# GpSimd's residual adds held until a gate chain is done, language rows made earlier, and TensorE's transposes and corrections moved forward

## The chip, the cores and the metric

The kernel runs on one core of a Trainium2 chip. The metric is device microseconds of one execution, the median of several runs; less is better.

## The reference, cut to what matters

Tokens (8 batches of 128, 512 features) pass two routed low-rank layers, and the result is added to x:

```
base   = x @ W.T                                   # layer 1 (cond); layer 2 (ffn) has W_base and a bias
logits = x @ Wr.T  (+ 5.0 * one_hot(language of the batch), layer 1 only)
topw, topi = top_k(logits, 2);  gates = softmax(topw) placed at topi       # 8 experts
h      = einsum('btd,erd->bter', x, A)             # 8 experts x rank 16 = 128 columns
y      = base + 2 * einsum('bter,bte,eor->bto', h, gates, B)
return x + layer2(layer1(x))
```

## The kernel before

The text calls the layers 0 and 1. All products are made in about full fp32 precision from two fp32r parts: a high part `hi` (copied by ScalarE) and a low part `lo` = whole - hi (subtracted by VectorE); `product` (lines 477 to 481) is three matmuls, hi x hi, lo x hi and hi x lo. PSUM has 8 banks of 128 x 512.

First TensorE multiplies the weights of both layers with each other: the A stage (lines 591 to 601, `a_done`) and the B stage (lines 603 to 611). ScalarE (`hi_a`) and VectorE (`lo_a`) split the A stage's output. Then `small_sums` gives for each of 8 token tiles the 128 columns of h and the 8 logits of both layers, copied by ScalarE to `small` (`take_small`, `small_out`).

The large product of x with the combined weights is a Strassen-like scheme: for each of two column halves u the seven block products p1 to p7 of 128 x 512 outputs, six matmuls each. P1, P5, P6 and P7 are intermediate sums; ScalarE copies each from PSUM to `terms` (`copy_term`, `term_out`), and GpSimd adds four of them per u to x in place (`add_term`, line 190, `x_plus`).

The gates of a layer (VectorE, `gates`, lines 345 to 387) are a chain of some 30 small operations: `logit` (layer 0: the small logits plus 5.0 x `lang`; layer 1: `second`, three adds of corrections in PSUM to `small`), eight maxima, `diff`, eight index searches, `hot`, then, after ScalarE's exponential (`exp_out`), `den`, a reciprocal, `pair`, `hotw`, `gate`, and two products `gated` of 128 x 512, one for each half of the tokens (`gated_done`). TensorE transposes `gated` (four 128 x 128 transposes a half, `transposes`), ScalarE takes the high part (`hi_gated`, `g_hi`) and VectorE the low part (`lo_gated`, `g_lo`). The transposed gates of layer 0 give the `corrections` to the h and logits of layer 1 (24 matmuls of 136 columns, in three groups), so layer 1's gates follow layer 0's. `lora1` and `lora2` (three matmuls of 512 columns each) add the low-rank parts of layer 0 and layer 1 to the nine final pieces in PSUM (`FINALS`), VectorE's `finish` adds bias and x, and SP stores the piece.

The order on every engine is written out by hand, and each engine works through its list strictly in order; semaphores hold an instruction until its operands are there. TensorE's order is in lines 625 to 671. The input loads are issued by SP in the order of lines 164 to 173. `BANK_T` and `CORRECTIONS` (lines 47 and 49) say which PSUM banks transposes and corrections use. GpSimd waits for nothing but `term_out` once the early sums are done.

Of the kernel before, what the change touches and what calls it, by code (L numbers as in the profile page):

```python
# [4 lines left out]
P = 128  # L5
D = 512
KC = D // P
E = 8
R = 16
ER = E * R  # L10
NB = 8
# [32 lines left out]
BANK_B = (5, 6, 0, 1, 7)  # L44
BANK_SMALL = (2, 3, 4)
BANK_C22, BANK_C12, BANK_C11, BANK_C21 = (5, 1), (6, 2), (7, 3), (0, 4)
BANK_T = (3, 4, 4, 4)

CORRECTIONS = [(3, 0, 3), (4, 3, 6), (3, 6, 8)]
BANK_LAST = 5  # L50
Q = HT // 2

# [8 lines left out]
def adaln_ffn(nc: bass.Bass, s1_d, xt_d, m1_d, m2b_d, b2_d, bias_d, ids_d, out_d):  # L61
# [3 lines left out]
    ALU = mybir.AluOpType  # L65
    ACT = mybir.ActivationFunctionType

    with ExitStack() as ctx:
# [28 lines left out]
        ids = sb("ids", [P, NB], i32)  # L97
# [12 lines left out]
        iota_i = sb("iota_i", [P, E], i32)  # L110
        iota = sb("iota", [P, E], f32)
        lang = sb("lang", [P, NB, E], f32)
# [21 lines left out]
        ident_set = sem("ident_set")  # L134
# [26 lines left out]
        @block.sync  # L161
        def _(sp):

            for n, (k, a, b) in enumerate(S1_LOADS):
                sp.dma_start(s1[:, k, a:b], s1_d[k, :, a:b]).then_inc(in_s1[n], 16)
            sp.dma_start(m2b, m2b_d).then_inc(in_m2b, 16)
            sp.dma_start(m1[:], m1_d).then_inc(in_m1, 16)
            for h in range(HALVES):
                sp.dma_start(xt[:, h], xt_d[h]).then_inc(in_x[h], 16)
                if h == 0:  # L170
                    sp.dma_start(ids[:], ids_d).then_inc(in_ids, 16)
            sp.dma_start(b2[:], b2_d).then_inc(in_b2, 16)
            sp.dma_start(bias[:], bias_d).then_inc(in_bias, 16)
            for n, (_, h, j, _, a, b) in enumerate(FINALS):
                sp.wait_ge(z_out, n + 1)
                sp.dma_start(out_d[h, j, :, a:b], result[:, h, j, a:b]).then_inc(stored, 16)
            sp.wait_ge(stored, 16 * len(FINALS))

        @block.gpsimd
        def _(pool):  # L180
            nc.gpsimd.memset(ident[:], 0.0).then_inc(ident_set, 1)
            nc.gpsimd.iota(iota_i[:], [[1, E]], base=0, channel_multiplier=0).then_inc(iota_set, 1)
            pool.wait_ge(ident_set, 1)
            nc.gpsimd.affine_select(out=ident[:], in_=ident[:], compare_op=ALU.not_equal, fill=1.0, base=0,
                                    pattern=[[-1, P]], channel_multiplier=1).then_inc(ident_set, 1)

            def add_term(u, term, h, j):
                n = 4 * u + TERMS[term]
                pool.wait_ge(term_out, n + 1)
                nc.gpsimd.tensor_tensor(result[:, h, j, :], result[:, h, j, :], terms[:, n, :],  # L190
                                        ALU.add).then_inc(x_plus, 1)


            pool.wait_ge(x_hi, 4)
            pool.wait_ge(x_lo, 4)
            pool.wait_ge(s_sum, 4)
            add_term(0, "P1", 0, 0)
            add_term(0, "P5", 1, 2)
            add_term(0, "P6", 0, 2)
            add_term(0, "P7", 1, 0)  # L200
            add_term(1, "P1", 0, 1)
            add_term(1, "P5", 1, 3)
            add_term(1, "P6", 0, 3)
            add_term(1, "P7", 1, 1)

        @block.scalar
        def _(act):
# [22 lines left out]
            def exponential(n):  # L230
                act.wait_ge(exp_in, n + 1)
                nc.scalar.activation(expd[:], diff[:], ACT.Exp).then_inc(exp_out, 1)

            def hi_gated(layer, h):
                n = 2 * layer + h
                act.wait_ge(tr_done, n + 1)
                nc.scalar.copy(gt_h[layer][:, h, :], ps[:, BANK_T[n], :]).then_inc(g_hi, 1)  # L237

            def copy_term(u, term, bank):
                n = 4 * u + TERMS[term]  # L240
                act.wait_ge(s_lo, n // 2 + 1)
                act.wait_ge(term_done, n + 1)
                nc.scalar.copy(terms[:, n, :], ps[:, bank, :]).then_inc(term_out, 1)  # L243
# [47 lines left out]
            copy_term(0, "P6", BANK_C22[0])  # L291
            exponential(0)
            copy_term(0, "P7", BANK_C22[0])
            copy_term(1, "P1", BANK_C22[1])
            copy_term(1, "P5", BANK_C12[1])
            hi_gated(0, 0)
            hi_gated(0, 1)
            copy_term(1, "P6", BANK_C22[1])
            copy_term(1, "P7", BANK_C22[1])
            exponential(1)  # L300
            hi_gated(1, 0)
            hi_gated(1, 1)

# [1 line left out]
        def _(dve):  # L305
# [3 lines left out]
            def then(instruction):  # L309

                steps[0] += 1
                instruction.then_inc(dve_step, 1)
                dve.wait_ge(dve_step, steps[0])

            def lo(out, whole, hi):
                return nc.vector.tensor_tensor(out, whole, hi.bitcast(f32), ALU.subtract)  # L316
# [96 lines left out]
            for k in range(0, KC, 2):  # L413
                dve.wait_ge(m2b_hi, k // 2 + 1)
                lo(m2b_l[:, k:k + 2, :], m2b[:, k:k + 2, :], m2b_h[:, k:k + 2, :]).then_inc(m2b_lo, 1)
            for d in range(NS):
                lo_a(d)
            dve.wait_ge(in_m1, 16)
# [4 lines left out]
            for h in range(HALVES):  # L423
# [30 lines left out]
            lo_t(3)  # L454
            lo_s(4, 4)
            lo_t(4)
            dve.wait_ge(iota_set, 1)
            then(nc.vector.tensor_copy(iota[:], iota_i[:]))
            dve.wait_ge(in_ids, 16)
            then(nc.vector.tensor_tensor(lang[:], ids[:].unsqueeze(2).to_broadcast([P, NB, E]),  # L460
                                         iota[:].unsqueeze(1).to_broadcast([P, NB, E]), ALU.is_equal))
            gates(0)
            lo_gated(0, 0)
            lo_gated(0, 1)
# [11 lines left out]
        def _(pe):  # L476
# [66 lines left out]
            def p2(u):  # L543
                block_product(BANK_C11[u], x_block(0, 1), m_block(u, 1), True, False)

            def p4(u, bank, a=0, b=HT):
                pe.wait_ge(t_lo, 4)
                block_product(bank, x_block(1, 1), t_block(u, 4), True, False, a, b)

            def lora1(n):  # L550
                u, h, j, bank, a, b = FINALS[n]
                if bank == BANK_C22[u]:
                    pe.wait_ge(term_out, 4 * u + 4)
                rows = [t[:, KC, C0 + j * P:C0 + (j + 1) * P] for t in (cw_h, cw_l)] if j < 2 else \
                       [t[:, 2, (j - 2) * P:(j - 1) * P] for t in (zb_h, zb_l)]
                product(ps[:, bank, a:b], rows, [t[0][:, h, a:b] for t in (gt_h, gt_l)], False, False, True)

            def lora2(n):
                u, h, j, bank, a, b = FINALS[n]
                product(ps[:, bank, a:b], [t[:, j * P:(j + 1) * P] for t in (b2_h, b2_l)],  # L560
                        [t[1][:, h, a:b] for t in (gt_h, gt_l)], False, True, True).then_inc(z_done, 1)

            def transposes(layer, h):
                n = 2 * layer + h
                pe.wait_ge(gated_done, n + 1)
                for i in range(TILES):
                    last = nc.tensor.transpose(ps[:, BANK_T[n], i * P:(i + 1) * P], gated[:, TILES * h + i, :],  # L567
                                               ident[:])
                last.then_inc(tr_done, 1)

            def corrections(n):
                bank, a, b = CORRECTIONS[n]
                for i in range(a, b):
                    h, c = i // TILES, (i % TILES) * P
                    last = product(ps[:, bank, (i - a) * SM:(i - a + 1) * SM],
                                   [t[0][:, h, c:c + P] for t in (gt_h, gt_l)],
                                   [t[:, KC, SM:2 * SM] for t in (cw_h, cw_l)], True, True)
                last.then_inc(corr_done, 1)
# [51 lines left out]
            p3(0)  # L630
            p7(0)
            p2(0)
            p4(0, BANK_C21[0])


            p1(1)
            pe.wait_ge(small_out, NB)
            p5(1)
            pe.wait_ge(ident_set, 2)
            transposes(0, 0)  # L640
            transposes(0, 1)
            p6(1)
            pe.wait_ge(g_lo, 2)
            corrections(0)
            corrections(1)
            pe.wait_ge(corr_added, 1)
            corrections(2)
            p3(1)
            p7(1)
            for n in range(4):  # L650
                lora1(n)
            pe.wait_ge(corr_added, 3)
            p2(1)
            transposes(1, 0)
            for n in (4, 5, 6):
                lora1(n)
            pe.wait_ge(g_lo, 3)
            transposes(1, 1)
            pe.wait_ge(b2_lo, 1)
            lora2(0)  # L660
            lora2(1)
            pe.wait_ge(g_lo, 4)
            for n in range(2, 7):
                lora2(n)
            for n in (7, 8):
                u, _, _, bank, a, b = FINALS[n]
# [41 lines left out]
```

## Time and profile before

| | us |
|---|---|
| median of 3 runs | 75.33 (75.15 to 75.74) |
| the profiled execution | 75.17 |
| its span in the profile, first to last instruction | 73.4 |
| TensorE busy | 69.1 (94%) |
| VectorE busy | 54.2 (74%) |
| ScalarE busy | 31.9 (44%) |
| GpSimd busy | 11.7 (16%) |

The granted TensorE clock was 1.00 of full speed over the whole span. Times of rows are microseconds from the span's start. PE is TensorE, PEld its weight loads, DVE VectorE, ACT ScalarE, POOL GpSimd, SP the engine that issues the DMAs. Matmuls are pipelined, so a matmul's length is more than its distance to the next one's start; L479 to L481 are the three matmuls of a `product`, whatever called it, and L316 is every low part on VectorE.

### The profile page before, as it was taken

What the parts mean: (1) busy time and instruction counts of PE and PEld (TensorE: products, weight loads), DVE (VectorE), ACT (ScalarE), POOL (GpSimd) and SP (SyncE); (2) the same over time, 40 slices, a digit from 0 to 9 for tenths busy, and PEclk for the clock granted to TensorE, in tenths of its full rate; (3) what the DMA queues carried; (4) which work ended last, traced back from release to release, by engine and by line L of the source; (5) the groups of instructions that cost most, each with busy time, mean ns of one, the idle gap of its engine ahead of it and who ended that gap; (6) DMA issues with size and microseconds to landing.
All of it is one profiled execution on the core that took longest, in us unless ns stands there. A gap on an engine that the chain in (4) does not pass through costs nothing.

```text
span 73.4 us, 1131 instructions
## 1 busy us (share of the span) xinstructions
PE 69.1 (94%) x407; PEld 60.3 (82%) x407; DVE 54.2 (74%) x124; ACT 31.9 (44%) x57; POOL 11.7 (16%) x15
## 2 busy tenths in 40 slices
PE   5979999999999999999999999998999999999950
PEld 2259999999999999999888888868988888688940
DVE  0073599179999999999999998556794963499630
ACT  6166592689989990983733030563003021300000
POOL 4000000000000000000089460686003300000000
DMA  1999999950000000000000000000000000029962
GB/s 9 304 321 386 408 435 395 414 209 9 0 0 0 4 0 0 0 0 0 0 0 0 9 0 0 0 4 0 0 9 0 0 0 0 0 92 379 381 221 72
DMA packets 3173, 7.45 MB, mean 102 GB/s; under 512 B 608, under 2 KB 992, under 8 KB 2912
## 3 DMA queue, kind: packets, MB, share of 16 engines
q1 hardware_dynamic: 3168, 7.38, 26.7%
q8 instruction: 3, 0.05, 0.3%
q14 instruction: 2, 0.02, 0.1%
HBM read 5.28 MB, written 2.10 MB: 101 GB/s over the span
## 4 chain that ended last, share of the span: by engine, by line
PE 85%; DMA 4%; DVE 3%; ACT 3%; issue 1%; DVEq 0%; ACTq 0%
PE ps L479 25%; PE ps L481 24%; PE ps L480 24%; PE ps L594 4%; DMA s<-in_s 4%; PE ps L598 4%; PE ps L597 4%; DVE m2b_l L316 2%; PE ps L567 1%; DVE g_l L316 1%; ACT g_h L237 1%; ACT s L243 1%; ACT s_h L247 1%; ACT m2b_h L237 1%; DVE xt L401 1%
## 5 line engine op out<-in xcount | busy, mean ns | idle before, releaser
L190 POOL TENSOR_TENSOR xt<-xt,s 128x512 f32<-128x512 f32 x8 | 10.9, 1371 | 45.3 <-ACT s L243 45.3
L316 DVE TENSOR_TENSOR s_l<-s,s_h 128x1024 fp32r<-128x1024 f32 (+5 forms) x11 | 10.0, 935 | 2.5 <-ACT s_h L247 2.5
L243 ACT COPY s<-ps 128x512 f32<-128x512 f32 x8 | 4.7, 586 | 12.2 <-PE ps L481 12.2
L479 PE MATMUL ps<-cw_h,xt_h 128*128 128x272 f32 x32 | 9.3, 289 | 0.0
L480 PE MATMUL ps<-cw_l,xt_h 128*128 128x272 f32 x32 | 9.2, 288 | 0.0
L481 PE MATMUL ps<-cw_h,xt_l 128*128 128x272 f32 x32 | 9.2, 287 | 0.0
L401 DVE SCALAR_TENSOR_TENSOR xt<-ps,bias,xt 128x512 f32<-128x512 f32 (+1 forms) x9 | 5.7, 688 | 1.6 <-PE ps L481 1.6
L247 ACT CAST s_h<-s 128x256 fp32r<-128x256 f32 (+4 forms) x7 | 4.5, 668 | 3.7 <-DMA s<-in_s 3.6
L480 PEld LDWEIGHTS ps<-cw_l,xt_h 128*128 128x128 f32 x32 | 6.0, 189 | 0.0
L481 PEld LDWEIGHTS ps<-cw_h,xt_l 128*128 128x128 f32 x32 | 6.0, 188 | 0.0
L479 PEld LDWEIGHTS ps<-cw_h,xt_h 128*128 128x128 f32 x32 | 6.0, 188 | 0.0
L480 PE MATMUL ps<-m2b_l,s_h 128*128 128x256 f32 x20 | 5.6, 281 | 0.0
L479 PE MATMUL ps<-m2b_h,s_h 128*128 128x256 f32 x20 | 5.6, 281 | 0.0
L481 PE MATMUL ps<-m2b_h,s_l 128*128 128x256 f32 x20 | 5.6, 279 | 0.0
L598 PE MATMUL ps<-s_h,s_l 128*128 128x392 f32 x15 | 5.1, 341 | 0.0
L597 PE MATMUL ps<-s_l,s_h 128*128 128x392 f32 x15 | 5.1, 340 | 0.0
L220 ACT CAST s_h<-s 128x1024 fp32r<-128x1024 f32 x4 | 4.2, 1057 | 1.9 <-DVE s L322 1.9
L479 PE MATMUL ps<-s_h,mt_h 128*128 128x512 f32 x12 | 4.8, 400 | 0.0
L316 DVE TENSOR_TENSOR xt_l<-xt,xt_h 128x1024 fp32r<-128x1024 f32 x4 | 4.8, 1221 | 0.0
L481 PE MATMUL ps<-s_h,mt_l 128*128 128x512 f32 x12 | 4.7, 394 | 0.0
L480 PE MATMUL ps<-s_l,mt_h 128*128 128x512 f32 x12 | 4.7, 392 | 0.0
L215 ACT CAST xt_h<-xt 128x1024 fp32r<-128x1024 f32 x4 | 4.2, 1077 | 0.0
(120 smaller groups left out, 173.1 us busy)
## 6 DMA issues: line engine op xcount, KB each, us to landing
xt<-in_xt SPq DMA_DIRECT2D x2, 1024.0 KB, 9.7
out<-xt SPq DMA_DIRECT2D x7, 256.0 KB, 2.1
s<-in_s SPq DMA_DIRECT2D x2, 516.0 KB, 5.7
m2b<-in_m2b SPq DMA_DIRECT2D x1, 512.0 KB, 6.8
s<-in_s SPq DMA_DIRECT2D x1, 324.0 KB, 4.3
m<-in_m SPq DMA_DIRECT2D x1, 272.0 KB, 7.1
s<-in_s SPq DMA_DIRECT2D x1, 260.0 KB, 2.9
s<-in_s SPq DMA_DIRECT2D x1, 256.0 KB, 3.1
```

The lines of the kernel that those rows point to most:

```text
L190: nc.gpsimd.tensor_tensor(result[:, h, j, :], result[:, h, j, :], terms[:, n, :], ALU.add).then_inc(x_plus, 1)
L215: nc.scalar.copy(xt_h[:, h, 2 * c:2 * c + 2, :], xt[:, h, 2 * c:2 * c + 2, :]).then_inc(x_hi, 1)
L220: nc.scalar.copy(xs_h[:, n - 1], xs[:, n - 1]).then_inc(s_hi, 1)
L243: nc.scalar.copy(terms[:, n, :], ps[:, bank, :]).then_inc(term_out, 1)
L247: nc.scalar.copy(s1_h[:, k, a:b], s1[:, k, a:b]).then_inc(s1_hi, 1)
L316: return nc.vector.tensor_tensor(out, whole, hi.bitcast(f32), ALU.subtract)
L401: nc.vector.scalar_tensor_tensor(result[:, h, j, a:b], ps[:, bank, a:b], bias[:, j:j + 1], result[:, h, j, a:b], ALU.add, ALU.add).then_in ...
L479: nc.tensor.matmul(out, lhs[0], rhs[0], start=start, stop=False, skip_group_check=again)
L480: nc.tensor.matmul(out, lhs[0], rhs[1], start=False, stop=False, skip_group_check=again)
L481: return nc.tensor.matmul(out, lhs[1], rhs[0], start=False, stop=stop, skip_group_check=again)
L597: nc.tensor.matmul(ps[:, d, 0:RA], weight(k, d)[0], m2a(k)[1], start=False, stop=False)
L598: nc.tensor.matmul(ps[:, d, 0:RA], weight(k, d)[1], m2a(k)[0], start=False, stop=False)
```

## The change

The load of `ids` is issued ahead of both x loads instead of between them. VectorE makes `iota` and `lang` after the low parts of `m2b`, ahead of `lo_a`, instead of directly ahead of `gates(0)`. GpSimd's four adds for u = 0 wait until both halves of layer 0's `gated` are written, and the four for u = 1 until both of layer 1's are. ScalarE's high parts of layer 0's transposed gates go ahead of the copies of P1 and P5 of u = 1, and its second exponential ahead of the copies of P6 and P7. On TensorE the transposes of layer 0 go ahead of `p4(0)`, all corrections ahead of `p5(1)`, the transposes of layer 1 follow `lora1(0)` and `lora1(1)`, and `p2(1)` and `lora1(5)` follow the other `lora1`. Banks of transposes and corrections change to fit. The instructions and their shapes are the same.

```diff
--- before.py
+++ after.py
@@ -44,9 +44,9 @@
 BANK_B = (5, 6, 0, 1, 7)
 BANK_SMALL = (2, 3, 4)
 BANK_C22, BANK_C12, BANK_C11, BANK_C21 = (5, 1), (6, 2), (7, 3), (0, 4)
-BANK_T = (3, 4, 4, 4)
-
-CORRECTIONS = [(3, 0, 3), (4, 3, 6), (3, 6, 8)]
+BANK_T = (3, 4, 4, 3)
+
+CORRECTIONS = [(2, 0, 3), (3, 3, 6), (4, 6, 8)]
 BANK_LAST = 5
 Q = HT // 2
 
@@ -165,10 +165,9 @@
                 sp.dma_start(s1[:, k, a:b], s1_d[k, :, a:b]).then_inc(in_s1[n], 16)
             sp.dma_start(m2b, m2b_d).then_inc(in_m2b, 16)
             sp.dma_start(m1[:], m1_d).then_inc(in_m1, 16)
+            sp.dma_start(ids[:], ids_d).then_inc(in_ids, 16)
             for h in range(HALVES):
                 sp.dma_start(xt[:, h], xt_d[h]).then_inc(in_x[h], 16)
-                if h == 0:
-                    sp.dma_start(ids[:], ids_d).then_inc(in_ids, 16)
             sp.dma_start(b2[:], b2_d).then_inc(in_b2, 16)
             sp.dma_start(bias[:], bias_d).then_inc(in_bias, 16)
             for n, (_, h, j, _, a, b) in enumerate(FINALS):
@@ -194,10 +193,13 @@
             pool.wait_ge(x_hi, 4)
             pool.wait_ge(x_lo, 4)
             pool.wait_ge(s_sum, 4)
+
+            pool.wait_ge(gated_done, 2)
             add_term(0, "P1", 0, 0)
             add_term(0, "P5", 1, 2)
             add_term(0, "P6", 0, 2)
             add_term(0, "P7", 1, 0)
+            pool.wait_ge(gated_done, 4)
             add_term(1, "P1", 0, 1)
             add_term(1, "P5", 1, 3)
             add_term(1, "P6", 0, 3)
@@ -291,13 +293,13 @@
             copy_term(0, "P6", BANK_C22[0])
             exponential(0)
             copy_term(0, "P7", BANK_C22[0])
+            hi_gated(0, 0)
+            hi_gated(0, 1)
             copy_term(1, "P1", BANK_C22[1])
             copy_term(1, "P5", BANK_C12[1])
-            hi_gated(0, 0)
-            hi_gated(0, 1)
+            exponential(1)
             copy_term(1, "P6", BANK_C22[1])
             copy_term(1, "P7", BANK_C22[1])
-            exponential(1)
             hi_gated(1, 0)
             hi_gated(1, 1)
 
@@ -413,6 +415,11 @@
             for k in range(0, KC, 2):
                 dve.wait_ge(m2b_hi, k // 2 + 1)
                 lo(m2b_l[:, k:k + 2, :], m2b[:, k:k + 2, :], m2b_h[:, k:k + 2, :]).then_inc(m2b_lo, 1)
+            dve.wait_ge(iota_set, 1)
+            then(nc.vector.tensor_copy(iota[:], iota_i[:]))
+            dve.wait_ge(in_ids, 16)
+            then(nc.vector.tensor_tensor(lang[:], ids[:].unsqueeze(2).to_broadcast([P, NB, E]),
+                                         iota[:].unsqueeze(1).to_broadcast([P, NB, E]), ALU.is_equal))
             for d in range(NS):
                 lo_a(d)
             dve.wait_ge(in_m1, 16)
@@ -454,11 +461,6 @@
             lo_t(3)
             lo_s(4, 4)
             lo_t(4)
-            dve.wait_ge(iota_set, 1)
-            then(nc.vector.tensor_copy(iota[:], iota_i[:]))
-            dve.wait_ge(in_ids, 16)
-            then(nc.vector.tensor_tensor(lang[:], ids[:].unsqueeze(2).to_broadcast([P, NB, E]),
-                                         iota[:].unsqueeze(1).to_broadcast([P, NB, E]), ALU.is_equal))
             gates(0)
             lo_gated(0, 0)
             lo_gated(0, 1)
@@ -630,37 +632,34 @@
             p3(0)
             p7(0)
             p2(0)
-            p4(0, BANK_C21[0])
-
-
-            p1(1)
             pe.wait_ge(small_out, NB)
-            p5(1)
             pe.wait_ge(ident_set, 2)
             transposes(0, 0)
             transposes(0, 1)
+            p4(0, BANK_C21[0])
+
+
+            p1(1)
+            pe.wait_ge(g_lo, 2)
+            for n in range(len(CORRECTIONS)):
+                corrections(n)
+            pe.wait_ge(corr_added, 1)
+            p5(1)
             p6(1)
-            pe.wait_ge(g_lo, 2)
-            corrections(0)
-            corrections(1)
-            pe.wait_ge(corr_added, 1)
-            corrections(2)
             p3(1)
             p7(1)
-            for n in range(4):
+            lora1(0)
+            lora1(1)
+            pe.wait_ge(corr_added, 3)
+            transposes(1, 0)
+            transposes(1, 1)
+            for n in (2, 3, 4, 6):
                 lora1(n)
-            pe.wait_ge(corr_added, 3)
+            pe.wait_ge(g_lo, 4)
             p2(1)
-            transposes(1, 0)
-            for n in (4, 5, 6):
-                lora1(n)
-            pe.wait_ge(g_lo, 3)
-            transposes(1, 1)
+            lora1(5)
             pe.wait_ge(b2_lo, 1)
-            lora2(0)
-            lora2(1)
-            pe.wait_ge(g_lo, 4)
-            for n in range(2, 7):
+            for n in range(7):
                 lora2(n)
             for n in (7, 8):
                 u, _, _, bank, a, b = FINALS[n]
```

## Rows read from the trace of the kernel before

**Rows 1.** The page's chain that ended last: shares of the span by engine.

```profile
PE 85%; DMA 4%; DVE 3%; ACT 3%; issue 1%; DVEq 0%; ACTq 0%
```

**Rows 2.** Timeline of TensorE: start, us, engine, line, operation, out<-in, shape, count.

```profile
42.81 0.39 PE L479 MATMUL ps<-xt_h,mt_h 128*128 128x512 f32 x1
...
46.99 1.03 PE L567 MATMUL ps<-ident,gated 128*128 128x128 f32 x8
47.78 0.48 PE L479 MATMUL ps<-s_h,mt_h 128*128 128x512 f32 x1
...
49.03 0.40 PE L481 MATMUL ps<-s_h,mt_l 128*128 128x512 f32 x1
49.77 0.33 PE L479 MATMUL ps<-cw_h,m2b_h 128*128 128x136 f32 x1 [0.34 <-DVE m2b_l L316]
...
52.50 0.44 PE L479 MATMUL ps<-s_h,zb_h 128*128 128x512 f32 x1
...
63.63 0.40 PE L481 MATMUL ps<-g_h,b_l 128*128 128x512 f32 x1
64.10 0.50 PE L479 MATMUL ps<-g_h,b_h 128*128 128x512 f32 x1
64.44 0.39 PE L480 MATMUL ps<-g_l,b_h 128*128 128x512 f32 x1
```

**Rows 3.** Waits of the weight loads, 42 to 74: us in total, times, longest.

```profile
PEld ps L479 <- DVE m2b_l L316: 0.8, 1, 0.8
PEld ps L479 <- DVE g_l L316: 0.5, 1, 0.5
```

**Rows 4.** Timeline of VectorE, gate chain of layer 0.

```profile
37.33 1.29 DVE L458 CAST iota<-iota_i 128x8 f32<-128x8 int32 x1
38.66 1.27 DVE L460 TENSOR_TENSOR lang<-ids,iota 128x64 f32<-128x64 int32 x1
39.96 1.22 DVE L349 SCALAR_TENSOR_TENSOR logit<-lang,small 128x64 f32<-128x64 f32 x1
...
43.20 1.11 DVE L372 TENSOR_TENSOR hot<-iota,place 128x128 f32<-128x128 f32 x1
44.35 0.17 DVE L376 TENSOR_SCALAR den<-expd 128x8 f32<-128x8 f32 x1
...
45.58 1.29 DVE L386 TENSOR_TENSOR gated<-small,gate 128x512 f32<-128x512 f32 x2
```

**Rows 5.** Timeline of GpSimd, the adds to x.

```profile
36.86 4.24 POOL L190 TENSOR_TENSOR xt<-xt,s 128x512 f32<-128x512 f32 x3 [35.48 <-ACT s L243]
42.87 1.30 POOL L190 TENSOR_TENSOR xt<-xt,s 128x512 f32<-128x512 f32 x1 [1.77 <-ACT s L243]
46.52 2.75 POOL L190 TENSOR_TENSOR xt<-xt,s 128x512 f32<-128x512 f32 x2 [2.35 <-ACT s L243]
```

**Rows 6.** Timeline of VectorE after layer 0's gates, to the last `finish`.

```profile
48.42 1.29 DVE L316 TENSOR_TENSOR m2b_l<-ps,m2b_h 128x512 fp32r<-128x512 f32 x2 [1.54 <-ACT m2b_h L237]
...
51.03 0.58 DVE L319 TENSOR_TENSOR second<-ps,small 128x408 f32<-128x408 f32 x1 [0.72 <-PE ps L481]
...
53.18 0.65 DVE L360 MAX8 top<-second 128x8 f32<-128x8 f32 x8
...
55.16 0.29 DVE L372 TENSOR_TENSOR hot<-iota,place 128x128 f32<-128x128 f32 x1
56.38 1.18 DVE L376 TENSOR_SCALAR den<-expd 128x8 f32<-128x8 f32 x1 [0.93 <-ACT expd L232]
...
70.76 0.48 DVE L401 SCALAR_TENSOR_TENSOR xt<-ps,bias,xt 128x256 f32<-128x256 f32 x1 [0.94 <-PE ps L481]
```

**Rows 7.** Early: VectorE's and SP's timelines, and a DMA (KB, us to landing).

```profile
14.33 0.57 DVE L316 TENSOR_TENSOR cw_l<-ps,cw_h 128x392 fp32r<-128x392 f32 x1 [1.58 <-ACT m2b L256]
...
4.57 0.59 SPq L169 DMA_DIRECT2D xt<-in_xt  x1
...
ids<-in_ids SPq DMA_DIRECT2D x1, 4.0 KB, 8.5
```

**Rows 8.** The page's groups: ScalarE's copies of P1, P5, P6, P7 (busy, mean ns).

```profile
L243 ACT COPY s<-ps 128x512 f32<-128x512 f32 x8 | 4.7, 586 | 12.2 <-PE ps L481 12.2
```

## The prediction

> **What bounds the kernel.** I read the page first. The chain that ended last is TensorE for 85% of the span [rows 1], so only what makes TensorE wait, or what comes after it, can change the time. Next came TensorE's instructions in order of time, by their starts. A 512-column matmul is followed by the next after 0.232 us: 18 of them lie between 42.81 and 46.99 (4.18 us) [rows 2]. Wherever a step is longer, TensorE stood still. From 42.81 to the end there are two such places. After the matmul of 49.03 the next could start at 49.26 and starts at 49.77: 0.51 us. After that of 63.63 it could start at 63.86 and starts at 64.10: 0.24 us; the step that follows (64.10 to 64.44) is 0.11 us longer than the rest, a restart. The view of waits names VectorE's low parts of the transposed gates for both: the corrections wait for g_lo 2, `lora2(2)` for g_lo 4 [rows 3] (its times count from the weight loads, so they are longer). Everything else on TensorE is gapless work that the change keeps.
>
> So 0.51 + 0.24 + 0.11 = 0.86 us is all that an order of matmuls can win here. The question is whether the new order really has every operand ready.
>
> **Why the gates are late before.** VectorE in order of time [rows 4] against GpSimd [rows 5]: the iota cast of 8 elements takes 1.29 us, the language rows 1.27, `logit` 1.22, `hot` 1.11. GpSimd's three adds run from 36.86 to 41.10, the fourth from 42.87 to 44.17; `logit` ends at 41.18 and `hot` at 44.31, each just after an add. In layer 1, with no add beside it, the same `hot` takes 0.29 [rows 6]. I therefore read these four as waits for GpSimd. Subtractions with one input in PSUM don't show it: the two at 48.42 take 1.29 together while GpSimd's adds run from 46.52 to 49.27 [rows 5, 6].
>
> The Trainium skill ("SBUF — State Buffer", section "SBUF: two separate sides") says that GpSimd and a VectorE operation with two SBUF inputs, or in a two-port mode, hold one port pair as an exclusive lock, for a whole instruction. The trace agrees (`hot` 1.11 us beside an add, 0.29 us alone). The rule also speaks against one part of this change: the adds now run beside `b2_l`, a subtraction of two SBUF tiles, which it would block for up to one add; the sum below stays as it is by it.
>
> **The change, part by part.**
>
> *Language rows at the first pass.* Two VectorE operations leave the chain of layer 0 (from 37.33 to 39.93) and run after the `m2b` low parts. VectorE is idle there for 1.58 us before 14.33, waiting for ScalarE [rows 7]. Their cost is at most what they took, 2.56 us, and hardly over 0.6 us, since twice the size (`hot`) takes 0.29 us without GpSimd, which has no adds this early. I take 0.6, hidden in the 1.58. They need `ids`, now issued in the place of the first x load, at 4.57. It landed 8.5 us after issue when it stood behind 1 MB of x; by that bound it lands at 13.1, and 13.1 + 0.6 = 13.7 is before 14.33 [rows 7]. So 0. The load is 4 KB, so x is put back by little; were the cover gone, the delay would first run into VectorE's queue up to `lo_t(4)`.
>
> *Gate chain 0 without GpSimd.* It starts at 37.33 instead of 39.96. `logit`: between 0 and 1.22 us; I take 0.29, that of the uncontended `hot`, which is twice its size. From its end to `hot` 2.02 (41.18 to 43.20), `hot` 0.29, from the start of `den` to `gated` 1.23 (44.35 to 45.58), both `gated` 1.29, gaps 0.07: 37.33 + 0.32 + 2.02 + 0.33 + 1.23 + 1.29 = 42.52; the first half is done by 41.9 [rows 4, 6]. `den` (at 40.0) needs ScalarE's exponential, which stands behind the copy of P6: that product's last matmul starts 19 steps before 42.81, at 38.40, and lasts 0.40; with 0.59 for a copy [rows 8] and some 0.2 for the exponential it is there at 39.7.
>
> *Transposes ahead of `p4(0)`.* TensorE reaches them at 42.81, the first half ready 0.9 us earlier. The second, 0.4 us later, is ready 0.7 us earlier. The cost is unchanged: eight take 0.79 (46.99 to 47.78) [rows 2]. What stood between them and the corrections was `p6(1)` alone, six steps; now it is `p4(0)` and `p1(1)`, twelve. From the first transpose to the first correction took 2.78 us before (46.99 to 49.77), with ScalarE held up by a copy. So g_lo 2 is there by 42.81 + 2.78 = 45.6 at the latest. TensorE arrives at 42.81 + 0.79 + 12 x 0.232 + 0.09 (first step after transposes, 47.78 to 49.03 being five steps of 1.25) = 46.5. The stall of 0.51 goes.
>
> *Corrections ahead of `p5(1)`.* 24 matmuls, 2.73 us as before (49.77 to 52.50), until 49.2. `p5(1)` now needs corr_added 1, the read of their first bank. Before it was there 1.84 us after the first correction (51.03 + 0.58 - 49.77): 48.3, if VectorE is free. In front of it stands `b2_l`, at about 45.5, about 0.65 us long (half of the 1.29 for two of its size). GpSimd's four adds of 1.3 to 1.4 us, released by gated_done 2, run from 42.6 to 47.8 or 48.2. If `b2_l` waits for one add, it ends by 47.5, ahead of `second(0)` at 47.7. So 0.
>
> *Second chain.* Corrections end at 49.2; the last `second` at about 50.0. Layer 1's own times hold, now without the add beside `den` (1.18 us [rows 6]): 2.27 from the first maximum to the end of `hot` (53.18 to 55.45), 0.04, 1.23, 1.29: `gated` done at 54.9. Between lie p5, p6, p3, p7 and two `lora1` from 49.2: 30 steps, 7.0 us, so the second transposes come at 56.2. ScalarE's exponential now stands ahead of the copies of P6 and P7; it waits for `diff`, which follows 0.65 us of maxima, at about 50.9 [rows 6]. The copy of P6 is due by 53.4, so it has about 2 us to spare. g_lo 4: 56.2 + 2.8 = 59.0; `p2(1)`, after four `lora1`, comes at 56.2 + 0.79 + 2.87 = 59.9. The stall of 0.24 and its restart go.
>
> *GpSimd's last four adds* start at 54.9 and end at 54.9 + 5.6 = 60.5. The first `finish` that needs them is `finish(4)`, behind the fifth `lora2`, 24 steps after 59.9, at 65.5. So 0, with 5 us to spare. *The end:* the last `finish` runs from 70.76 to 71.24 [rows 6] behind the last matmul, and the last output behind it. Same instructions, so TensorE's gain comes through whole.
>
> **Sum.** -0.86. Joining the transposes of layer 1 (0.79 for eight against two lots before) is within 0.02. The first correction's step was about 0.05 longer than its fellows; if that isn't part of the stall, it was never to be won. Between -0.81 and -0.88; I take -0.84. The profiled execution would go from 75.17 (span 73.4) to 74.33. It is 0.16 under the median of 75.33, from which the same step gives **74.5 us**, 1.1% faster.
>
> **The rivals.**
>
> *The gate chain keeps its old lengths* (the other side). If `logit` and `hot` are slow for another reason than GpSimd, only the two moved operations leave the chain: 37.33 + (46.87 - 39.96) = 44.24 for the second half, 43.6 for the first. TensorE then waits at 42.81, and the transposes end at 44.64 instead of 43.60: +1.04, so 75.33 - 0.84 + 1.04 = 75.5, slower than before by 0.2. This mechanism begins to cost once the second half is later than 43.2, and undoes the gain at about 44.05. For it: 4.2 us of matmuls that covered the chain are gone. Against it: four ends that follow the ends of the adds, and `hot` at 0.29 alone. Chance 0.10.
>
> *GpSimd holds VectorE back elsewhere.* If `b2_l` gets no turn between back-to-back adds, it ends at 48.2 + 0.65 = 48.85, `second(0)` at 49.45, and `p5(1)`, due at 49.2, waits 0.3: 74.8. For it: the iota cast, the language rows and `logit` all lost a whole add each. Against it: each of them did end after one add. It decides from 48.6 on for `b2_l`'s end. Chance 0.12.
>
> *`ids` late.* If its landing is after 13.7, VectorE's first pass shifts by as much, and with it the x sums. Up to 1 us of it is absorbed before the products; beyond, it is paid in full. The bound of 13.1 speaks against it. With all that I haven't seen, chance 0.08, at 75.4 or more.
>
> **How the numbers follow.** Main case 0.70, with its own range 74.2 to 74.8. Within 1% is about what a measurement of this kernel can tell from no change, that is 74.58 to 76.08. The main case's 74.5 is only 0.1 under that edge, so I split it 0.54 faster, 0.16 same. The rivals give the rest: same 0.24, slower 0.06. Range 74.2 to 75.1: the main case and the middle rival, leaving out the two dearest.
>
> **What would show it.** Right: no step of TensorE over 0.35 us between 42.8 and the end; `logit` and `hot` near 0.3 us; the first transposes at 42.8, the corrections at 46.5, the last matmul about 0.84 us earlier than before. Wrong: a gap in front of the first transposes (chain 0 late), in front of `p5(1)` (corr_added 1, `b2_l` over 1.5 us long), in front of `p7(1)` (exponential on ScalarE), or a longer first pass of VectorE before 14.4. If TensorE ends 0.84 us earlier and the time does not follow, the output is what ends last.

## The result

| | before | changed |
|---|---|---|
| median, us | 75.50 (75.15 to 76.08, 6 runs) | 74.38 (73.91 to 74.64, 6 runs) |
| ratio | | 0.9845 (95% interval 0.9806 to 0.9885) |
| the profiled execution, us | 75.17 | 74.38 |
| its span, us | 73.4 | 72.6 |

The change makes the kernel 1.5% faster, 1.12 us by the medians; a second measurement of the same kernel (run e10 below) gave 0.9882 (0.9824 to 0.9939). The forecast was 74.5 us and 1.1%.

The chain that ended last, from the page of the changed kernel, to be read against [rows 1]:

```profile
PE 90%; DMA 4%; ACT 1%; DVE 1%; issue 0%; DVEq 0%
```

Before, VectorE's 3% and ScalarE's 3% stood in that chain mostly because TensorE waited for the low parts of the gates, which VectorE makes from ScalarE's high parts. They are now 1% each, the first input and the last `finish`.

TensorE's timeline of the changed kernel, against [rows 2] (start, us, engine, line, operation, out<-in, shape, count; line numbers are those of the changed kernel, L481 to L483 the three matmuls of a `product`):

```profile
34.67 0.40 PE L481 MATMUL ps<-xt_h,cw_h 128*128 128x512 f32 x1
...
43.04 1.04 PE L569 MATMUL ps<-ident,gated 128*128 128x128 f32 x8
43.83 0.48 PE L481 MATMUL ps<-xt_h,mt_h 128*128 128x512 f32 x1
...
46.45 0.40 PE L483 MATMUL ps<-xt_h,cw_l 128*128 128x512 f32 x1
46.69 0.23 PE L481 MATMUL ps<-cw_h,m2b_h 128*128 128x136 f32 x1
46.75 0.28 PE L482 MATMUL ps<-cw_l,m2b_h 128*128 128x136 f32 x1
...
49.32 0.45 PE L481 MATMUL ps<-s_h,mt_h 128*128 128x512 f32 x1
...
56.32 1.04 PE L569 MATMUL ps<-ident,gated 128*128 128x128 f32 x8
...
69.61 0.28 PE L483 MATMUL ps<-g_h,b_l 128*128 128x256 f32 x1
```

TensorE's timeline of the kernel before, the start of `p1(0)` and the last matmul:

```profile
34.45 0.40 PE L479 MATMUL ps<-xt_h,cw_h 128*128 128x512 f32 x1
...
70.37 0.28 PE L481 MATMUL ps<-g_h,b_l 128*128 128x256 f32 x1
```

A step is the time from one matmul's start to the next one's. From the transposes at 43.04 to the last matmul at 69.61 no step is longer than 0.32 us. The corrections follow the last step of `p1(1)` after 0.24 us (46.45 to 46.69); before, the step ahead of them took 0.74 (49.03 to 49.77). From the same place in the order, 42.81, to the last matmul at 70.37 it was 27.56 us before; now it is 26.57: 0.99 us less. The stretch from `p1(0)` to the last matmul is the same in the profile of e10 (34.49 to 69.43) as here (34.67 to 69.61), 34.94 us; before it was 35.92.

VectorE's timeline of the changed kernel, the first pass and the gate chains, against [rows 4, 6]; GpSimd's adds follow, against [rows 5]:

```profile
13.25 0.16 DVE L419 CAST iota<-iota_i 128x8 f32<-128x8 int32 x1
13.45 0.22 DVE L421 TENSOR_TENSOR lang<-ids,iota 128x64 f32<-128x64 int32 x1
14.55 0.57 DVE L318 TENSOR_TENSOR cw_l<-ps,cw_h 128x392 fp32r<-128x392 f32 x1 [0.88 <-ACT m2b L258]
...
37.56 0.22 DVE L351 SCALAR_TENSOR_TENSOR logit<-lang,small 128x64 f32<-128x64 f32 x1
...
39.79 0.29 DVE L374 TENSOR_TENSOR hot<-iota,place 128x128 f32<-128x128 f32 x1
...
41.35 1.29 DVE L388 TENSOR_TENSOR gated<-small,gate 128x512 f32<-128x512 f32 x2
44.36 1.29 DVE L318 TENSOR_TENSOR m2b_l<-ps,m2b_h 128x512 fp32r<-128x512 f32 x2 [1.72 <-ACT m2b_h L239]
45.57 1.67 DVE L318 TENSOR_TENSOR b_l<-b,b_h 128x512 fp32r<-128x512 f32 x1
47.84 0.58 DVE L321 TENSOR_TENSOR second<-ps,small 128x408 f32<-128x408 f32 x1 [0.60 <-PE ps L483]
...
52.31 0.17 DVE L378 TENSOR_SCALAR den<-expd 128x8 f32<-128x8 f32 x1
...
53.54 1.29 DVE L388 TENSOR_TENSOR gated<-second,gate 128x512 f32<-128x512 f32 x2
57.65 1.29 DVE L318 TENSOR_TENSOR g_l<-ps,g_h 128x512 fp32r<-128x512 f32 x2 [2.81 <-ACT g_h L239]
```

GpSimd's timeline of the changed kernel:

```profile
42.91 5.47 POOL L189 TENSOR_TENSOR xt<-xt,s 128x512 f32<-128x512 f32 x4 [41.52 <-DVE gated L388]
54.91 5.02 POOL L189 TENSOR_TENSOR xt<-xt,s 128x512 f32<-128x512 f32 x4 [6.54 <-DVE gated L388]
```

The iota cast takes 0.16 instead of 1.29 us, the language rows 0.22 instead of 1.27, `logit` 0.22 instead of 1.22, `hot` 0.29 instead of 1.11, layer 1's `den` 0.17 instead of 1.18. Layer 0's `gated` is written at 42.64, 4.2 us earlier than before, and TensorE takes it at 43.04.

The span fell by 0.8 and not by 0.99 us, since `p1(0)` began at 34.67 in this execution, 0.2 later than in the profiled one of before. That comes from an input: two steps of TensorE, at 7.45 and 7.77, took 0.32 and 0.28 us where they took 0.18 before, for a high part that ScalarE could copy only at 7.21, when its load was there, and ScalarE waited 4.1 us for loads in all instead of 3.6. In the profiles of e1 to e4 and e6 to e10, `p1(0)` began between 34.33 and 35.21. The times compared are medians; the stretch behind `p1(0)` is read from single executions.

Some executions, of the kernel before too, are slower than the rest (two of four in e1, one each in e5 and e7, two in e8): the ratios leave them out and the medians below hold them, but for e1, whose time is that of the other two, 77.46 and 77.52 (the median of all is 78.25), without a ratio.

### The profile page after: what moved, and what is told of

The parts are those of the page before. It is cut to its first block, busy times and chain, and to the rows that moved or that the text cites. A ratio compares the mean times of both kernels' runs of the same rounds, so it can differ in the third digit from the quotient of the medians.

```text
span 72.6 us, 1132 instructions
## 1 busy us (share of the span) xinstructions
PE 68.8 (95%) x407; PEld 60.4 (83%) x407; DVE 50.3 (69%) x124; ACT 32.0 (44%) x57; POOL 11.3 (16%) x15
## 2 busy tenths in 40 slices
DMA packets 3173, 7.45 MB, mean 103 GB/s; under 512 B 608, under 2 KB 992, under 8 KB 2912
## 4 chain that ended last, share of the span: by engine, by line
PE 90%; DMA 4%; ACT 1%; DVE 1%; issue 0%; DVEq 0%
PE ps L481 25%; PE ps L483 25%; PE ps L482 25%; PE ps L596 5%; DMA s<-in_s 4%; PE ps L600 4%; PE ps L599 4%; PE ps L569 2%; ACT s_h L249 1%; DVE xt L403 1%; DVEq L402 0%
## 5 line engine op out<-in xcount | busy, mean ns | idle before, releaser
L481 PE MATMUL ps<-cw_h,xt_h 128*128 128x272 f32 x32 | 9.3, 290 | 0.0
L483 PE MATMUL ps<-cw_h,xt_l 128*128 128x272 f32 x32 | 9.2, 287 | 0.0
L483 PEld LDWEIGHTS ps<-cw_h,xt_l 128*128 128x128 f32 x32 | 6.0, 188 | 0.0
L481 PEld LDWEIGHTS ps<-cw_h,xt_h 128*128 128x128 f32 x32 | 6.0, 188 | 0.0
L481 PE MATMUL ps<-m2b_h,s_h 128*128 128x256 f32 x20 | 5.6, 281 | 0.0
L483 PE MATMUL ps<-m2b_h,s_l 128*128 128x256 f32 x20 | 5.6, 279 | 0.0
L481 PE MATMUL ps<-s_h,mt_h 128*128 128x512 f32 x12 | 4.8, 398 | 0.0
L483 PE MATMUL ps<-s_h,mt_l 128*128 128x512 f32 x12 | 4.7, 395 | 0.0
```

The lines of the kernel that those rows point to most:

```text
L481: nc.tensor.matmul(out, lhs[0], rhs[0], start=start, stop=False, skip_group_check=again)
L483: return nc.tensor.matmul(out, lhs[1], rhs[0], start=False, stop=stop, skip_group_check=again)
```

## The experiments

Times are medians, ratios are to the kernel before on the same chip with their 95% interval; where a gap is named, it is what a step of TensorE was longer than usual for its shape (0.232 us for a matmul of 512 columns, 0.109 for a transpose), and a second summand is what the steps right behind it were longer.

| run | what it is | us | ratio | TensorE's gaps from p1(0) on |
|---|---|---|---|---|
| e1 | changed, adds free | 77.5 | | 1.47 + 0.13, 1.11 + 0.06 |
| e2 | gate parts alone, old order | 75.41 | 0.9986 (0.9953 to 1.0019) | 0.50, 0.24 + 0.11 |
| e3 | changed, language rows late | 74.57 | 0.9883 (0.9825 to 0.9942) | none |
| e4 | new order alone | 81.26 | 1.0752 (1.0677 to 1.0827) | 3.58, 1.11 + 0.06, and a lower clock |
| e5 | changed, `ids` last | 77.85 | 1.0352 (1.0283 to 1.0421) | none; 2.6 ahead of p1(0) |
| e6 | changed, only the first wait | 75.59 | 1.0015 (0.9979 to 1.0052) | 1.11 + 0.06 |
| e7 | changed, only the second wait | 75.89 | 1.0077 (1.0042 to 1.0112) | 1.47 + 0.13 |
| e8 | changed, layer 1's order as before | 74.99 | 0.995 (0.9915 to 0.9985) | 0.24 + 0.11 |
| e9 | gate parts, layer 1's new order | 75.87 | 1.0083 (1.0048 to 1.0118) | 0.50, 0.83 + 0.13 |
| e10 | the changed kernel again | 74.23 | 0.9882 (0.9824 to 0.9939) | none |

**e2, the gate chain without the order.** The kernel before, with the waits on GpSimd, the language rows at the first pass and `ids` ahead of x:

```diff
...
+            pool.wait_ge(gated_done, 2)
             add_term(0, "P1", 0, 0)
...
+            pool.wait_ge(gated_done, 4)
             add_term(1, "P1", 0, 1)
...
```

> The kernel before with the parts that concern the gate chain alone: adds held until gated is written, language rows at the first pass, ids ahead of x; TensorE's and ScalarE's orders and the banks are those of before. Theory (the gain is TensorE's stalls of 0.51 and 0.24 us, and these come from the few matmuls between transposes and their users): gated is ready 4 us earlier, nobody takes it earlier, both stalls stay, the time is that of before within 0.2 us. Rival (earlier gates are the gain): 74.5.

VectorE's timeline of e2, layer 0:

```profile
41.28 1.29 DVE L387 TENSOR_TENSOR gated<-small,gate 128x512 f32<-128x512 f32 x2
```

TensorE's timeline of e2 at the corrections:

```profile
49.17 0.40 PE L482 MATMUL ps<-s_h,mt_l 128*128 128x512 f32 x1
49.90 0.33 PE L480 MATMUL ps<-cw_h,m2b_h 128*128 128x136 f32 x1 [0.34 <-DVE m2b_l L317]
```

`gated` is written at 42.57, 4.3 us earlier than before, and the corrections still stand 0.50 us (49.17 + 0.23 to 49.90) for the same low parts: the old order puts the transposes where they were, six matmuls ahead of their user. The ratio is 0.9986. A faster gate chain alone is worth nothing that can be measured.

**e4, the order without the gate chain.** The changed kernel without the waits on GpSimd and with the language rows back in front of `gates(0)`:

```diff
-            pool.wait_ge(gated_done, 2)
             add_term(0, "P1", 0, 0)
...
-            pool.wait_ge(gated_done, 4)
             add_term(1, "P1", 0, 1)
...
```

> TensorE's and ScalarE's new orders and banks (and ids ahead of x) alone: the adds are free and the language rows late, as before. Theory (the matmuls that hid the gate chain are gone): gated of layer 0 is written at 46.5 to 47.5, TensorE stands 3 to 4 us in front of the first transposes, the time is 77 to 78.5, slower than before by some 2 us. Rival (the order wins by itself): 74.5.

TensorE's timeline of e4 behind the wait:

```profile
47.14 1.62 PE L567 MATMUL ps<-ident,gated 128*128 128x128 f32 x8 [3.41 <-DVE gated L386]
48.42 0.78 PE L479 MATMUL ps<-xt_h,mt_h 128*128 128x512 f32 x1
48.99 0.63 PE L480 MATMUL ps<-xt_l,mt_h 128*128 128x512 f32 x1
49.42 0.63 PE L481 MATMUL ps<-xt_h,mt_l 128*128 128x512 f32 x1
```

TensorE of e4 by stretches: us, busy and count, granted clock as a share of full speed, DMA share, GB/s:

```profile
43.30:47.10 3.80, 0.43 (x2) 1.00 0.00 0
47.10:48.40 1.30, 1.26 (x8) 0.70 0.00 0
48.40:51.10 2.70, 2.70 (x9) 0.51 0.00 0
51.10:54.00 2.90, 2.90 (x22) 1.00 0.01 3
```

The gap in front of the transposes is 3.58 us, as the theory said, but the time is 2.8 us above its range. Two terms were missing. After the gap the granted clock was 0.51, that is 1.2 instead of 2.4 GHz, until 51.1, and a 512-column step took 0.43 instead of 0.23 us. The six steps that were too long took 1.2 us more than in the changed kernel, and the transposes themselves 0.5 more. And layer 1's chain, with adds in it again, held up the second transposes by 1.17. 74.38 + 3.58 + 1.2 + 0.5 + 1.17 is 80.8, and this execution's `p1(0)` began 0.5 late, at 35.21. So the two halves of the change need each other: one alone is worth 0, the other alone costs 5.6 us. TensorE's new order was only tried with ScalarE's: `p5(1)` now stands behind the corrections, and ScalarE's old order, with the copy of P5 ahead of the high parts that the corrections need, could not run with it.

**e1, e6 and e7, the waits on GpSimd.** The changed kernel without both waits (e1), without the second (e6), without the first (e7):

```diff
-            pool.wait_ge(gated_done, 2)
             add_term(0, "P1", 0, 0)
...
-            pool.wait_ge(gated_done, 4)
             add_term(1, "P1", 0, 1)
```

> The changed kernel, but GpSimd's adds wait for nothing but term_out again. Theory (an add holds up VectorE's two-input operations in the gate chain): logit loses about 1 us to the first add, hot about 0.5 to the third, gated about 1 to the fourth; gated of layer 0 is written near 45 instead of 42.6, TensorE stands 0.5 to 1.7 us in front of the first transposes, and the time is 75.0 to 76.2. Rival (logit and hot were slow for another reason, the waits on gated_done do nothing): 74.4, no gap.

> The changed kernel without the second of the two waits on gated_done: the four adds of u = 1 follow their copies. Theory (layer 1's gates have 2 us to spare in front of the second transposes): adds beside den or hot cost the chain 1 to 2 us, TensorE shows no gap or one below 0.3 us, and the time is 74.3 to 74.7. Rival (both waits are needed): 75 or more.

> The changed kernel without the first of the two waits: the four adds of u = 0 run during layer 0's gates. Theory: all of the loss of the kernel with free adds is here, within 0.3 us of it. Rival (the loss is shared between the two chains): halfway.

VectorE's timeline of e7, layer 0's chain:

```profile
37.48 0.22 DVE L350 SCALAR_TENSOR_TENSOR logit<-lang,small 128x64 f32<-128x64 f32 x1
37.74 0.64 DVE L361 MAX8 top<-logit 128x8 f32<-128x8 f32 x8
38.42 0.47 DVE L366 TENSOR_TENSOR diff<-top 128x8 f32<-128x8 f32 x1
...
40.35 1.15 DVE L377 TENSOR_SCALAR den<-expd 128x8 f32<-128x8 f32 x1
...
42.57 2.32 DVE L387 TENSOR_TENSOR gated<-small,gate 128x512 f32<-128x512 f32 x2
```

GpSimd's timeline of e7, the first three adds:

```profile
37.02 4.46 POOL L189 TENSOR_TENSOR xt<-xt,s 128x512 f32<-128x512 f32 x3 [35.63 <-ACT s L244]
```

TensorE's timeline of e7 at the first transposes:

```profile
42.73 0.40 PE L482 MATMUL ps<-xt_h,cw_l 128*128 128x512 f32 x1
44.43 1.17 PE L568 MATMUL ps<-ident,gated 128*128 128x128 f32 x8 [1.31 <-DVE gated L387]
```

VectorE's timeline of e6, layer 1's chain:

```profile
52.05 1.13 DVE L373 TENSOR_TENSOR hot<-iota,place 128x128 f32<-128x128 f32 x1
53.22 1.23 DVE L377 TENSOR_SCALAR den<-expd 128x8 f32<-128x8 f32 x1
...
55.51 2.37 DVE L387 TENSOR_TENSOR gated<-second,gate 128x512 f32<-128x512 f32 x2
```

TensorE's timeline of e6 at the second transposes:

```profile
56.38 0.60 PE L568 MATMUL ps<-ident,gated 128*128 128x128 f32 x4
57.94 0.66 PE L568 MATMUL ps<-ident,gated 128*128 128x128 f32 x4 [0.95 <-DVE gated L387]
```

An add hits at most one operation here, and which one is a matter of when its copy is done. In e7 `logit` slips through in 0.22 us and the eight maxima take their usual 0.64 us beside an add; `diff` (0.47 instead of 0.17), `den` (1.15 instead of 0.17) and `gated` (2.32 instead of 1.29) pay, 2.3 us together. In e1 the same three are hit by the same amounts. So the sum in the expectation of e1 for layer 0 was about right (2.5), but of its operations only `gated` was. Its time, 77.5, is 1.3 us above the expected range, since the expectation left layer 1's chain out. In e6 three adds follow their copies into layer 1's chain: `hot` + 0.84, `den` + 1.06, `gated` + 1.08, that is 2.98 us and not the "1 to 2" expected, against 1.9 us to spare (in the changed kernel the second half of `gated` is written at 54.83 and wanted at 56.76). So the expectation of e6 fell: the second wait is needed too, and without it the whole gain is gone (ratio 1.0015). Of e7 too: the loss isn't all in layer 0. It is shared, 1.60 us in e7 and 1.17 in e6, and e1 has the two side by side.

**e3, the language rows.** The changed kernel with the two operations moved back:

```diff
-            dve.wait_ge(iota_set, 1)
-            then(nc.vector.tensor_copy(iota[:], iota_i[:]))
...
             lo_t(4)
+            dve.wait_ge(iota_set, 1)
+            then(nc.vector.tensor_copy(iota[:], iota_i[:]))
...
             gates(0)
```

> The changed kernel with iota and the language rows back in front of gates(0). Theory: without an add beside them they take 0.16 and 0.22 us, the chain ends 0.46 us later, at 43.1 against a need at 43.4, so no gap and 74.4. Rival (this move carries part of the gain): a gap in front of the first transposes of 0.2 us or more, 74.6 to 74.9.

74.57 us and a ratio of 0.9883, no gap in front of the transposes: with the adds held, this move carries nothing that can be measured. It makes room of 0.4 us in the chain; in e3 `gated` was written at 42.79 and its second half wanted at 43.1.

**e5, the place of the small load.** The changed kernel with `ids` issued behind all other inputs:

```diff
-            sp.dma_start(ids[:], ids_d).then_inc(in_ids, 16)
             for h in range(HALVES):
...
             sp.dma_start(bias[:], bias_d).then_inc(in_bias, 16)
+            sp.dma_start(ids[:], ids_d).then_inc(in_ids, 16)
```

> The changed kernel with the load of ids issued last of all inputs, so that it lands near 17 us. Theory (the first pass of VectorE has 1.5 us of cover ahead of lo_a, and the x parts another 0.9): VectorE waits some 3 us for ids, TensorE stands 2 to 2.5 us in front of small_sums for the low parts of x, and the time is 76.3 to 77.2. Rival (the place of the load does not matter): 74.4. Rival (no cover behind lo_a, paid in full): 77.5.

VectorE's timeline of e5, the first pass:

```profile
17.16 0.22 DVE L421 TENSOR_TENSOR lang<-ids,iota 128x64 f32<-128x64 int32 x1 [4.35 <-DMA ids<-in_ids]
```

TensorE's timeline of e5, the first step of `small_sums`:

```profile
24.69 0.36 PE L481 MATMUL ps<-cw_h,xt_h 128*128 128x272 f32 x1 [1.62 <-DVE xt_l L318]
```

ScalarE's timeline of e5, the cast ahead of the fourth copy of `small`:

```profile
32.51 1.05 ACT L222 CAST s_h<-s 128x1024 fp32r<-128x1024 f32 x1 [2.57 <-DVE s L324]
```

4 KB at the wrong place cost 3.5 us by the medians, 2.8 in the profiled execution (77.22). `ids` landed at 17.1, VectorE's `lo_a` began at 17.42 instead of 14.55, 2.9 us late. The gap in front of `small_sums` is 1.86 us with its restart, a little under the 2 to 2.5 of the first theory: 1 us is covered there. But 0.7 of that comes back in two later gaps in `small_sums`, 0.33 and 0.38 us: for the x low parts of the second half, and for the copies of `small`, which stand on ScalarE behind a cast that waits 2.57 us for VectorE's sums. So the cover I had counted is mostly only put off. The rival "paid in full", 77.5, was nearer the time than the theory's 76.3 to 77.2; the profiled execution took 77.22, and what the median has above that no view explains.

**e8 and e9, the halves of the order.** e8 is the changed kernel with the old order behind `p7(1)`, as in the diff; e9 is e2 with the new order there and ScalarE's second exponential ahead of the copy of P7:

```diff
...
             p7(1)
-            lora1(0)
-            lora1(1)
+            for n in range(4):
+                lora1(n)
             pe.wait_ge(corr_added, 3)
+            p2(1)
             transposes(1, 0)
+            for n in (4, 5, 6):
+                lora1(n)
+            pe.wait_ge(g_lo, 3)
             transposes(1, 1)
...
```

> The changed kernel with TensorE's order behind p7(1) as before (transposes of layer 1 apart, p2(1) ahead of them, both on bank 4). Theory (each stall goes by its own part of the order): the 0.51 us stays away, the wait for g_lo 4 of 0.24 us with its restart of 0.11 comes back, so 0.35 us over the changed kernel, 74.7 to 74.9. Rival (with layer 1's gates earlier the second wait goes by itself): as the changed kernel, no gap.

> The kernel of the gate parts alone (TensorE's order of before up to p7(1)) with the new order behind p7(1), and ScalarE's second exponential ahead of the copy of P7. Theory (the new place of layer 1's transposes pays only because the corrections went forward): gated of layer 1 is written at 57.4 and 58.0, TensorE wants it at 56.7, a gap of 0.6 to 1.3 us in front of or between the transposes takes more than the 0.35 us won, 75.7 to 76.2. Rival (the two halves of the order are independent): 75.1, 0.35 us under the kernel before.

The waits of the weight loads in e8, 40 to 75:

```profile
PEld ps L481 <- DVE g_l L318: 0.5, 1, 0.5
```

TensorE's timeline of e9 at the second transposes:

```profile
56.54 0.40 PE L482 MATMUL ps<-m2b_h,zb_l 128*128 128x512 f32 x1
57.60 1.17 PE L568 MATMUL ps<-ident,gated 128*128 128x128 f32 x8 [0.67 <-DVE gated L387]
```

In e8 the second wait of [rows 3] is back as it was, and the first is gone: each stall falls to its own part of the order. The time, 74.99, is 0.1 above the expected range. In e9 layer 1's `gated` is ready too late for its new place, since the corrections were not moved: 0.83 + 0.13 us of gap take more than the 0.35 won, and the kernel is slower than before. The order of layer 1 pays only behind that of layer 0. (e8's 0.995 against e10's 0.988 would be 0.5 us for the second stall, where the trace has 0.35; the intervals allow both.)

**e10, the changed kernel again.**

> The changed kernel itself, beside the two others on the same chip, to narrow its ratio: by the trace 1.0 us less on TensorE, so 0.987 of the kernel before; by the first measurement 0.981 to 0.989.

74.23 us, 0.9882. Both intervals hold the 0.987 of the trace.

## Why the prediction was right, point by point

- **What can be won.** Both stalls and the restart went, 0.86 us. The term that was a little small is the first correction's step: I counted its 0.05 us as perhaps lost for good. It follows without a pause after 0.06 us (46.69 to 46.75) where it took 0.16 before, so 0.10 is won. With 0.02 from joined transposes that is 0.98, and the trace shows 0.99 where I took 0.84. The time forecast was 75.33 less 0.84; measured were 75.50 less 1.12. These two differences pull against each other, so it is in part luck that 74.38 lies so near 74.5; what the 1.12 has above the 0.99 is within the spread of the medians.
- **The gate chain without GpSimd.** Forecast 5.2 us long from `logit` on, measured 5.08 (37.56 to 42.64). That the adds are the cause, which the prediction inferred, is shown by e1, e6 and e7: `den` and `hot` at the same place in the chain take 0.17 and 0.29 us without and 1.13 to 1.23 beside an add. The rule of the Trainium skill cited ahead ("SBUF — State Buffer", "SBUF: two separate sides") fits them.
- **`b2_l` beside the adds.** It took 1.67 us instead of 0.68, one add's wait, and ended at 47.24, 0.6 ahead of `second(0)`, as forecast. The rival in which it gets no turn before the last add is out. The adds paid as well: 5.47 us for these four, against 5.02 for the four of u = 1, which have only subtractions with an input in PSUM beside them.
- **The times to spare.** g_lo 2 was there at 45.65, wanted at 46.69; `second(0)` at 48.42, wanted at 49.32; layer 1's `gated` at 54.83, wanted at 56.32; g_lo 4 at 58.94, wanted at 59.99. All four within 0.3 us of the forecast distances.
- **Language rows at the first pass.** 0.38 us at 13.25 and 13.45, with 0.88 us of VectorE's idle time left ahead of `lo_a`: hidden, as forecast. What its place is worth was priced by e5: there the prediction was wrong, for it let up to 1 us of lateness be absorbed before the products, and e5 shows 0.3 absorbed of 2.9.
- **The gate chain keeping its lengths.** That rival did not come about. e7 is its nearest relative: `gated` 2.3 us later than in the changed kernel, a time 0.4 us above the kernel before, where the rival said 0.2.
- **The edge of 1%.** 1.5 and 1.2% are on the faster side, though the interval of e10 reaches 0.6%. The forecast lay so near the edge that sizes decide here, 0.15 us on TensorE and the spread of the medians, and not a mechanism.

## What to carry to other kernels

A stall of the busiest engine goes when its operand is made earlier *and* the order lets the engine use it; here one alone was worth 0 (e2) and the other alone cost 5.6 us (e4). Work for a slow helper is best put where the engine that it holds up has nothing to lose, and the place should be bound by a wait rather than by when its input happens to come: three adds that drifted into a chain of small operations made it 3 us longer, and the whole gain was gone (e6). Before a small load is made a condition of an early step, look at what is queued ahead of it (e5).

## What the runs showed of the hardware

- VectorE operations of 8 to 128 elements beside a GpSimd add took up to 1.29 us instead of 0.16 to 0.29: the iota cast 1.29 (before) against 0.16, `den` 1.23 (e6) against 0.17, `hot` 1.13 (e6) against 0.29. Each ended 0.03 to 0.15 us after an add, whatever its own size. Not every operation is hit: maxima beside an add took their usual 0.64 us for eight (e7), and operations with one input in PSUM (`lo_gated`, `second`) their usual length (changed kernel).
- After TensorE stood for 3.6 us (e4), the granted clock was 0.51 in the stretch from 48.4 to 51.1 us and the steps 0.43 instead of 0.23 us, so that this gap cost 1.7 us more than itself. After the gaps of 1.5 us in e1 and e7 the matmuls behind the transposes had their usual steps.
- The start of the products moves by up to 0.9 us between executions of kernels whose work on TensorE is the same up to there (34.33 in e3 to 35.21 in e4), more than most of what is compared here. Between these two it isn't the landing of the first input: both begin its matmuls at 4.10. TensorE's timeline of e3, then of e4:

```profile
4.10 1.49 PE L596 MATMUL ps<-s_h 128*128 128x392 f32 x5 [0.18 <-ACT s_h L249]
```

```profile
4.10 2.07 PE L594 MATMUL ps<-s_h 128*128 128x392 f32 x5 [0.18 <-ACT s_h L247]
```

  In e4 these matmuls and the next two follow each other after 0.33 us and more, in e3 soon after 0.18. The ratio is that of the steps behind e4's wait to the usual ones, but the view of stretches gives a clock of 1.00 in both, so that it was the clock isn't shown.
